# A four-layer attention, expert and recurrence kernel: first stage by batch, and job rows fetched unscaled with their weights applied by lane

## The chip, the cores and the metric

The kernel runs on one core of one Trainium2 chip. The metric is device time in microseconds (us) for one execution of the whole program. Five engines matter: PE (TensorE, matmuls), DVE (VectorE), ACT (ScalarE), POOL (GpSimd) and SP (SyncE, which here only issues DMAs). POOL issues the indirect DMAs.

## The reference, cut to what matters

```python
x = x + attention(layernorm(x), W)      # 4 x 512 tokens of 128, 16 heads of 8
x = x + ffn(layernorm(x))               # 2 of 8 experts, hidden 352
x = x + hgrn(layernorm(x))              # convolutions of 4 taps, gated recurrence
x = x + ffn(layernorm(x))               # the same experts

# attention: q, k, v, and log_g = log_sigmoid(gates) from one projection; log_G = cumsum(log_g)
Z = 2 * log(abs(q @ k.T) + 1e-7) + log(scale) + log_G[t] - log_G[s]     # causal
P = exp(Z - rowmax(Z)); y = (P @ v) / sum(P)
# ffn: scores = softmax(x @ gate_w.T); top 2 by scores + bias
routed = x[token_idx] * top_score
out[token_idx] += (silu(routed @ w1[e]) * (routed @ w3[e])) @ w2[e]
```

## The kernel before

The program is written by hand as five instruction streams, one per engine; each engine runs its own in order, and semaphores (`s_...`) join them. Tokens stand in 16 tiles of 128, four to a batch.

**Front** (up to about 55 us). x is loaded whole, normed in halves of two batches (`norm_stats_half`, `norm_root_half`, `norm_apply_half`, L149 to L179), turned on PE and projected (`proj_tensor`, L523, L529). ACT takes q, k, v and the gate columns z out of PSUM. The gates go in two halves through ACT (abs, exp, ln), DVE (`lg` L596, sums, parts `G3`, differences L616) and PE. So that abs(score) squared stays in range, q is multiplied by a factor `fs` made from the largest abs(q) and abs(k) of a batch: DVE reduces along the row (`mx`, L633), POOL over the partitions (`bound_pool`, L497, a PARTITION_ALL_REDUCE), DVE makes the factor (`bound_scale_vector`, L639 to L644). q and k are split into three bf16 parts each (`parts_vector`), stored to DRAM and loaded as stacks QS and KS of 102 rows (`stack_sync`), so that one bf16 matmul gives a float score.

**Heads** (about 55 to 250 us). 64 heads `hh` stand in 16 groups `G` of four, four groups per batch, and 80 steps `U`, five per group. In a step PE makes scores (L742) and gate differences (L765, L767); DVE takes abs of them to A (L837); ACT makes E = exp(difference) (L893, a ring of four tiles: E of head hh waits for `s_PD >= hh-3`) and PP = square (L884); POOL multiplies PP by E (L933) once per head and makes decayed values `vp` (L685) for the next batch in six pieces; PE sums (L781, L795), ACT and PE turn the sums (L805), DVE combines them (L857 to L861). The routing of the first job group stands in steps 59 to 71 (the table `IN_HEADS`).

**Jobs** (the rest). Each ffn is two groups of 23 jobs (`JOBS`), 92 in all; `m` is the group, `hf` its half of the tokens. A job is 128 lanes of one expert. Rows scaled by their weight (`scale_scalar`, L1125, 16 ACT copies per group in two bursts of eight) are stored to `scaled_rows`; POOL fetches a job's rows (L1287), PE turns them (L1343) and makes both products (L1373, L1376), ACT silu (L1447), DVE `hid` (L1514), PE the last product (L1389), ACT `ysb` (L1454), POOL writes rows out (L1295). The preparation of the next group stands between job slots (`IN_FIRST`, `IN_LATER`). It makes `injob` and `injobid` on DVE (L1200, L1202, 368 columns), `inlane` (L1208), and PE's 16 matmuls `number` (L1105) that give each lane of each job its token.

Of the kernel before, what the change touches and what calls it, by code (L numbers as in the profile page):

```python
# [65 lines left out]
def build(nc, x, W, Wi, Wf, Wg, conv_i, conv_f, gnw, Wo, gate_w, ebias, w1, w2, w3, out):  # L66
# [3 lines left out]
    xs_d = [nc.dram_tensor(f"scaled_rows{m}", [HT * TOPK * P, C], F32, kind="Internal").ap() for m in range(4)]  # L70
# [4 lines left out]
    with ExitStack() as ctx:  # L75
# [33 lines left out]
        xs = xT[:, :].rearrange("p (i k c) -> p i k c", i=HT, k=TOPK)  # L109
# [7 lines left out]
        s_x = sem("s_x")  # L117
# [33 lines left out]

        def batch(b):
            return slice(TB * b, TB * b + TB)

        def norm_stats_half(hf):

            v = nc.vector
            t = slice(HT * hf, HT * hf + HT)
            for i in range(HT * hf, HT * hf + HT):
                ins = v.bn_stats(st6[:, i, :], xt[:, i, :])  # L160
            link(ins)
            for i in range(HT * hf, HT * hf + HT):
                ins = v.bn_aggr(mv[:, i, :], st6[:, i, :])
            link(ins)
            v.tensor_scalar(lnv[:, t], mv[:, t, 1], LN_EPS, None, ADD).then_inc(s_var, 1)

        def norm_root_half(hf):

            g = nc.gpsimd
            t = slice(HT * hf, HT * hf + HT)  # L170
            g.wait_ge(s_var, hf + 1)
            g.tensor_tensor(lnr[:, t], lnv[:, t], mhalf[:, :], ALU.pow).then_inc(s_std, 1)

        def norm_apply_half(hf):
            v = nc.vector
            v.wait_ge(s_std, hf + 1)
            for i in range(HT * hf, HT * hf + HT):
                v.tensor_scalar(xh[:, i, :], xt[:, i, :], mv[:, i, 0:1], lnr[:, i:i + 1], SUB, MUL).then_inc(s_norm, 1)

# [8 lines left out]
        def norm_sums(n, b):  # L188

            v = nc.vector  # L190
            if n == 1:
                v.wait_ge(s_xa, b + 1)
# [17 lines left out]
        def norm_root(n, b):  # L210

            g = nc.gpsimd
            g.wait_ge(s_var, 2 + NORMS.index((n, b)) + 1)
# [66 lines left out]
        injobid = sb("injobid", [P, TOPK * HT, 2, JOBS], BF16)  # L280
        idf = sb("idf", [P, JOBS])
# [56 lines left out]
        G3 = E[:, 0, 0:3 * TB * H].bitcast(BF16).rearrange("p (b i k h) -> p b i k h", b=2, i=TB, k=3)  # L338
# [26 lines left out]
        s_store = sem("s_store")  # L365
        s_stack = [sem("s_stack0"), sem("s_stack1")]
# [1490 lines left out]
```

## Time and profile before

| what | value |
|---|---|
| median of 3 runs | 602.78 us (601.86 to 604.3) |
| profiled execution, its span | 602.3 us |
| PE busy | 470.7 us, 78% |
| ACT, DVE | 334.9 and 334.1 us, 56% and 55% |
| POOL | 305.8 us, 51% |
| DMA queues | 43.52 MB, mean 72 GB/s |

The span is first to last instruction of one profiled execution; no time beside the span is given for that execution. The busy share says how long an engine had an instruction in it, not that it set the pace. Register, branch and semaphore instructions are not counted, and a DMA's issue neither.

### The profile page before, as it was taken

The numbers are of one execution on the slowest core, as the hardware profiler recorded it, in microseconds if no ns is written. First come the engines' busy times: TensorE is split into PE (matmuls) and PEld (weight loads), VectorE is DVE, ScalarE is ACT, GpSimd is POOL, SyncE is SP. The second block draws the span as 40 slices with busy tenths as digits, with TensorE's granted clock in tenths as the row PEclk, the third lists the DMA queues.
The fourth block names the chain that finished last, engine by engine and source line by source line (L and its number), as shares of the span: only waits on it lengthen the run. The fifth ranks groups of instructions, "written<-read, shape, count | busy, mean of one in ns | idle before, by whom it ended". The sixth has DMA issues, their size and how long they took to land. (4 is left out here: it accounts for less than half of the span.)

```text
span 602.3 us, 11488 instructions
## 1 busy us (share of the span) xinstructions
PE 470.7 (78%) x3813; PEld 332.8 (55%) x3813; DVE 334.1 (55%) x786; ACT 334.9 (56%) x656; POOL 305.8 (51%) x323
## 2 busy tenths in 40 slices
PE   2745998889989688789885897994789876779891
PEld 1333575556556455457564575773457664457670
DVE  4747884875885898232561276746366737032121
ACT  1553895876796766635652355465356445334350
POOL 3102573564473326837637475743565842566651
PEclk9985695977798676899998799998799988798896
DMA  5065064153165910201311311112311112241213
GB/s 143 6 142 99 7 156 83 42 120 69 23 151 174 196 74 10 56 23 43 73 65 47 95 41 40 29 35 87 110 35 32 38 30 87 59 125 42 47 37 118
DMA packets 36563, 43.52 MB, mean 72 GB/s; under 512 B 5996, under 2 KB 31492, under 8 KB 36484
## 3 DMA queue, kind: packets, MB, share of 16 engines
q1 hardware_dynamic: 30620, 30.72, 20.1%
q0 software_dynamic: 5888, 12.07, 8.1%
q8 instruction: 34, 0.56, 0.4%
q14 instruction: 21, 0.17, 0.1%
HBM read 25.91 MB, written 15.86 MB: 69 GB/s over the span
## 5 line engine op out<-in xcount | busy, mean ns | idle before, releaser
L1295 POOL DMA_INDIRECT token_out<-ysb,id_out x92 | 93.6, 1017 | 112.0 <-ACT ysb L1454 88.1
L933 POOL TENSOR_TENSOR PP<-PP,E 128x512 f32<-128x512 f32 x64 | 82.3, 1287 | 96.3 <-ACT PP L884 96.1
L1514 DVE TENSOR_TENSOR hid<-silu,ps 128x352 f32<-128x352 f32 x92 | 47.8, 520 | 147.1 <-PE ps L1376 87.9
L837 DVE TENSOR_SCALAR A<-ps 128x1024 int32<-128x1024 int32 x80 | 96.7, 1221 | 29.0 <-PE ps L742 26.5
L1287 POOL DMA_INDIRECT tiled<-scaled_rows,id_in x92 | 91.5, 995 | 26.7 <-issue 24.0
L884 ACT ACTIVATE PP<-A,feps 128x1024 f32<-128x1024 f32 x80 | 91.9, 1149 | 15.9 <-DVE A L837 15.8
L1355 ACT ACTIVATE turned<-ps 128x512 f32<-128x512 f32 (+2 forms) x104 | 56.9, 547 | 73.1 <-PE ps L1343 49.7
L1389 PE MATMUL ps<-room,turned 128*128 x552 | 82.0, 287 | 18.1 <-ACT ysb L1454 15.6
L1373 PE MATMUL ps<-room,turned 128*128 x184 | 78.7, 511 | 17.8 <-ACT silu L1447 14.0
L1389 PEld LDWEIGHTS ps<-room,turned 128*128 128x128 f32 x552 | 72.5, 200 | 21.7 <-issue 21.6
L1376 PE MATMUL ps<-room,turned 128*128 x184 | 75.6, 495 | 0.0
L742 PE MATMUL ps<-QS,KS 102*128 102x128 bf16 (+2 forms) x448 | 60.9, 283 | 10.6 <-issue 6.1
L1447 ACT ACTIVATE silu<-ps 128x352 f32<-128x352 f32 x92 | 42.5, 462 | 38.3 <-PE ps L1373 30.4
L742 PEld LDWEIGHTS ps<-QS,KS 102*128 102x128 bf16 x448 | 38.3, 114 | 29.0 <-issue 18.1
L1339 PEld LDWEIGHTS ps<-ident,hid 128*128 128x128 f32 x276 | 36.8, 147 | 31.6 <-issue 20.7
L1339 PE MATMUL ps<-ident,hid 128*128 128x128 f32 x276 | 47.7, 284 | 4.7 <-issue 2.9
L1376 PEld LDWEIGHTS ps<-room,turned 128*128 128x128 f32 x184 | 37.7, 205 | 22.5 <-issue 4.9
L1454 ACT ACTIVATE ysb<-ps 128x128 f32<-128x128 f32 x92 | 25.5, 277 | 38.6 <-remote 20.3
L893 ACT ACTIVATE E<-ps 128x512 f32<-128x512 f32 x64 | 37.8, 591 | 10.4 <-PE ps L767 10.4
L1373 PEld LDWEIGHTS ps<-room,turned 128*128 128x128 f32 x184 | 30.1, 203 | 23.4 <-issue 23.1
L781 PE MATMUL ps<-PP,vp 128*9 128x128 f32 x768 | 33.4, 330 | 2.2 <-issue 2.2
L1343 PE MATMUL ps<-ident,tiled 128*128 128x128 f32 x92 | 27.0, 294 | 10.1 <-DMA tiled<-scaled_rows,id_in 9.0
(211 smaller groups left out, 651.7 us busy)
## 6 DMA issues: line engine op xcount, KB each, us to landing
QS<-parts SPq DMA_DIRECT2D x24, 192.0 KB
KS<-parts SPq DMA_DIRECT2D x24, 192.0 KB
parts<-room SPq DMA_DIRECT2D x32, 128.0 KB, 2.4
scaled_rows<-xT SPq DMA_DIRECT2D x8, 512.0 KB
yb<-token_out SPq DMA_DIRECT2D x8, 512.0 KB, 4.0
room<-in_L_ffn_w_dram SPq DMA_DIRECT2D x2, 1408.0 KB, 9.2
tiled<-scaled_rows,id_in POOLq DMA_INDIRECT x92
token_out<-ysb,id_out POOLq DMA_INDIRECT x92
```

The source lines that it names most:

```text
L742: return pe.matmul(bank[:, col:col + width], KS[:, slot, h, P * j:P * j + P], QS[:, slot, h, t0:t0 + width], start=True, stop=True)
L837: v.tensor_scalar(A[:, U % 3, :].bitcast(I32), ps[:, bank:bank + 2, :].rearrange("p k t -> p (k t)").bitcast(I32), 0x7fffffff, None, ALU.b ...
L884: a.activation(PP[:, G % 2, 2 * p:2 * p + 2, :].rearrange("p k t -> p (k t)"), A[:, U % 3, :], ACT.Square, bias=feps[:, G // NG:G // NG + ...
L933: g.tensor_tensor(w, w, E[:, hh % 4, :], MUL).then_inc(s_PD, 1)
L1287: g.indirect_dma_start(rows[:, J % ROWS, :], None, xs_d[m], bass.IndirectOffsetOnAxis(ap=id_in[:, m % 2, s:s + 1], axis=0)).then_inc(s_row ...
L1295: g.indirect_dma_start(yr_d[m], bass.IndirectOffsetOnAxis(ap=id_out[:, m % 2, s:s + 1], axis=0), ysb[:, J % OUTS, :], None).then_inc(s_ret ...
L1339: ins = pe.transpose(ps[:, BK_R, P * c:P * c + P], hid[:, J % 2, P * c:P * c + P], ident[:, :])
L1355: a.activation(turned[:, n % 2, c0:c1, :].rearrange("p c l -> p (c l)"), ps[:, BK_R, P * c0:P * c1], ACT.Copy).then_inc(s_t, 1)
L1373: pe.matmul(ps[:, BK_A, 0:HID], turned[:, n % 2, 3, :], w13[:, bass.ds(e, 1), 0, :].squeeze(1), start=True, stop=True).then_inc(s_AB, 1)
L1376: pe.matmul(ps[:, BK_B + J % 2, 0:HID], turned[:, n % 2, 3, :], w13[:, bass.ds(e, 1), 1, :].squeeze(1), start=True, stop=True).then_inc(s_ ...
L1389: ins = pe.matmul(ps[:, BK_Y, 0:P], turned[0:hw, n % 2, c, :], w2s[0:hw, bass.ds(e, 1), c, :].squeeze(1), start=(c == 0), stop=(c == len(H ...
L1514: v.tensor_tensor(hid[:, J % 2, 0:HID], silu[:, J % 2, :], ps[:, BK_B + J % 2, 0:HID], MUL).then_inc(s_hid, 1)
```

## The change

First part: the front goes by batch. x of batch 0 is loaded ahead of the weights and each batch has a semaphore; norms go by batch; keys are projected before queries; values are copied after z. The bf16 parts of batch 0's keys are made and stored while the bound is found (`first_parts_vector`), and the stack of the first four heads is loaded first (`first_stack_sync`). Gates go in units of batch 0 and of batches 1 to 3. POOL writes the rows of ones beside the gate keys (`key_ones_pool`). The bound goes by batch; those of batches 2 and 3 stand in the heads (`LATE_BOUNDS`, `LATE_BOUNDS_POOL`, `LATE_SCALES`).

Second part: `scale_scalar` goes. SP stores the normed rows themselves (`rows_sync`, 256 KB per batch), the gather takes them by token, and the weight of each lane of each job is made as `score`: four small operations of DVE at `weigh`, three products of 368 columns (`parts`), 16 PE matmuls of 69 columns and a reduce (`scores`). silu takes it as its scale and hid multiplies by it.

```diff
         def proj_sync():
             for b in range(B):
-                sp.dma_start(xt[:, ...], x_rows[:, ...]).then_inc(s_x, 16)
-            sp.dma_start(Wrows[:, :, :], ...).then_inc(s_w, 16)
...
+                sp.dma_start(xt[:, ...], x_rows[:, ...]).then_inc(s_x[b], 16)
+                if b == 0:
+                    sp.dma_start(Wrows[:, :, :], ...).then_inc(s_w, 16)
...
-        def bound_pool(hf):
+        def bound_pool(b):
             g = nc.gpsimd
-            g.wait_ge(s_mx, 4 * (hf + 1))
-            b2 = slice(2 * hf, 2 * hf + 2)
-            g.partition_all_reduce(mxa[:, b2, :]..., mx[:, b2, :]..., P, ReduceOp.max).then_inc(s_mxa, 1)
+            g.wait_ge(s_mx, 2 * (b + 1))
+            g.partition_all_reduce(mxa[:, b, :], mx[:, b, :], P, bass.bass_isa.ReduceOp.max).then_inc(s_mxa, 1)
+            g.wait_ge(s_mxa, b + 1)
...
+        GATE_UNITS = ((0,), (1, 2, 3))
+        LATE_BOUNDS = {9: (2, 0), 10: (2, 1), 11: (3, 0), 12: (3, 1)}
+        LATE_SCALES = {17: 2, 18: 3}
+        LATE_BOUNDS_POOL = {11: 2, 12: 3}
...
         def heads_vector():
-            v.wait_ge(s_vz, 2 * B)
-            for k in (BK_OFF, BK_DIA):
-                v.memset(ps[:, k, :], 0.0).then_inc(s_zb, 1)
...
+                if U in (1, 2):
+                    v.memset(ps[:, (BK_OFF, BK_DIA)[U - 1], :], 0.0).then_inc(s_zb, 1)
+                if U in LATE_BOUNDS:
+                    bound_vector(*LATE_BOUNDS[U])
+                if U in LATE_SCALES:
+                    bound_scale_vector(LATE_SCALES[U])
...
         def heads_pool():
                     prepare_heads_pool(hh)
+                    if hh in LATE_BOUNDS_POOL:
+                        bound_pool(LATE_BOUNDS_POOL[hh])
...
-        def scale_scalar(m, part2):
-            for i in range(TB * part2, TB * part2 + TB):
-                for k in range(TOPK):
-                    ins = a.activation(xs[:, i, k, :], xh[:, HT * hf + i, :], ACT.Copy, scale=wts[:, k, i:i + 1])
-            ins.then_inc(s_scaled, 1)
...
+            if stage == "scores":
+                pe.wait_ge(s_scin, 3 * (m + 1))
+                for r in range(TOPK * HT):
+                    ins = pe.matmul(ps[:, BK_X, 0:3 * JOBS], inlane[:, r, :], injobsc[:, r, :, :]..., ...)
...
+            if stage == "parts":
+                for k in range(3):
+                    v.tensor_tensor(injobsc[:, :, k, :], injob[:], bc(wpart[:, k, :]..., wide), MUL).then_inc(s_scin, 1)
+            if stage == "scores":
+                v.wait_ge(s_scp, m + 1)
+                v.tensor_reduce(score[:, hf, :], ps[:, BK_X, 0:3 * JOBS]..., AX.X, ADD).then_inc(s_sc, 1)
...
-            a.activation(silu[:, J % 2, :], ps[:, BK_A, 0:HID], ACT.Silu).then_inc(s_silu, 1)
+            if s == 0:
+                a.wait_ge(s_sc, m + 1)
+            a.activation(silu[:, J % 2, :], ps[:, BK_A, 0:HID], ACT.Silu, scale=score[:, m % 2, s:s + 1]).then_inc(s_silu, 1)
...
-            v.tensor_tensor(hid[:, J % 2, 0:HID], silu[:, J % 2, :], ps[:, BK_B + J % 2, 0:HID], MUL).then_inc(s_hid, 1)
+            v.scalar_tensor_tensor(hid[:, J % 2, 0:HID], ps[:, BK_B + J % 2, 0:HID], score[:, m % 2, s:s + 1], silu[:, J % 2, :], MUL, MUL)
```

How it stands on the engines. Each row is a line, an operation and its tiles; a bare ISA row is the configuration instruction that stands on POOL where it goes from its ordinary operations to the reduce over partitions or back. First POOL in the heads, from head 9 (`PP` is the product with E, `vp` the decayed values of batch 1), before:

```order
L933 TENSOR_TENSOR PP<-PP,E 128x512 [waits s_Q,s_E]
L685 TENSOR_TENSOR vp<-va,dec 128x144
L933 TENSOR_TENSOR PP<-PP,E 128x512 [waits s_Q,s_E]
L685 TENSOR_TENSOR vp<-va,dec 128x144
L933 TENSOR_TENSOR PP<-PP,E 128x512 [waits s_Q,s_E]
```

And now, from head 11 on (L1026 is L933 of before, L763 is L685, L545 the reduce over partitions):

```order
L1026 TENSOR_TENSOR PP<-PP,E 128x512 [waits s_Q,s_E]
L545 ISA
L545 ISA mxa<-mx 128x2 [waits s_mx]
L763 ISA
L763 TENSOR_TENSOR vp<-va,dec 128x144 [waits s_mxa]
L1026 TENSOR_TENSOR PP<-PP,E 128x512 [waits s_Q,s_E]
L545 ISA
L545 ISA mxa<-mx 128x2 [waits s_mx]
L1026 ISA
L1026 TENSOR_TENSOR PP<-PP,E 128x512 [waits s_Q,s_E,s_mxa]
L1026 TENSOR_TENSOR PP<-PP,E 128x512 [waits s_Q,s_E] x9
```

Two reduces stand between the products of heads 11, 12 and 13, each between two configuration rows; the second one's way back stands ahead of the product of head 13.

DVE in the heads around steps 16 to 19, before (A is the abs of the scores, `tmp` and YS the combination of group 2):

```order
L857 TENSOR_TENSOR tmp<-ps,rowf 128x108 [waits s_OT]
L837 TENSOR_SCALAR A<-ps 128x1024 [waits s_Q,s_S]
L860 COPY YS<-ps 128x36 [waits s_Y,s_OT]
L861 TENSOR_TENSOR YS<-ps,tmp 128x3x36 [waits s_dve]
L837 TENSOR_SCALAR A<-ps 128x1024 [waits s_Q,s_S,s_Y]
L837 TENSOR_SCALAR A<-ps 128x1024 [waits s_Q,s_S] x2
```

And now (L921 is L837 of before; L700 to L705 make the factor of one batch):

```order
L921 TENSOR_SCALAR A<-ps 128x1024 [waits s_Q,s_S]
L952 COPY YS<-ps 128x36 [waits s_Y,s_OT]
L953 TENSOR_TENSOR YS<-ps,tmp 128x3x36 [waits s_dve]
L700 TENSOR_SCALAR mxa<-mxa 128x2 [waits s_mxa,s_Y]
L701 TENSOR_TENSOR fs<-mxa 128x1 [waits s_dve]
L702 TENSOR_SCALAR fs<-fs 128x1 [waits s_dve]
L703 RECIPROCAL fs<-fs 128x1 [waits s_dve]
L704 TENSOR_SCALAR fs<-fs 128x1 [waits s_dve]
L705 TENSOR_SCALAR feps<-fs 128x1 [waits s_dve]
L921 TENSOR_SCALAR A<-ps 128x1024 [waits s_Q,s_S]
L700 TENSOR_SCALAR mxa<-mxa 128x2 [waits s_mxa]
L701 TENSOR_TENSOR fs<-mxa 128x1 [waits s_dve]
L702 TENSOR_SCALAR fs<-fs 128x1 [waits s_dve]
L703 RECIPROCAL fs<-fs 128x1 [waits s_dve]
L704 TENSOR_SCALAR fs<-fs 128x1 [waits s_dve]
L705 TENSOR_SCALAR feps<-fs 128x1 [waits s_dve]
L921 TENSOR_SCALAR A<-ps 128x1024 [waits s_Q,s_S] x2
```

Two times six small operations, the first of each waiting for POOL's reduce, now stand ahead of A of step 18 and of step 19.

DVE at the end of the front, before (gate rows L623 and L625, factor L639 to L644, PSUM cleared L830, first A):

```order
L640 TENSOR_TENSOR fs<-mxa 128x2 [waits s_dve]
L641 TENSOR_SCALAR fs<-fs 128x2 [waits s_dve]
L642 RECIPROCAL fs<-fs 128x2 [waits s_dve]
L643 TENSOR_SCALAR fs<-fs 128x2 [waits s_dve]
L644 TENSOR_SCALAR feps<-fs 128x2 [waits s_dve]
L623 CAST room<-ps 48x512 [waits s_gTp]
L625 TENSOR_SCALAR room<-room 48x512 [waits s_gT]
L830 MEMSET ps 128x512 [waits s_vz]
L830 MEMSET ps 128x512
L837 TENSOR_SCALAR A<-ps 128x1024 [waits s_S]
```

And now (gate rows L685 and L687, differences L678 and L680, factor of batch 1 L700 to L705):

```order
L685 CAST room<-ps 48x512 [waits s_gTp]
L687 TENSOR_SCALAR room<-room 48x512 [waits s_gT]
L678 TENSOR_TENSOR dec<-Ct,Gt 128x3x16
L678 TENSOR_TENSOR dec<-Ct,Gt 128x3x32
L678 TENSOR_TENSOR dec<-Ct,Gt 128x3x48
L680 TENSOR_TENSOR rowf<-Gt,Ct 128x3x48
L700 TENSOR_SCALAR mxa<-mxa 128x2 [waits s_mxa]
L701 TENSOR_TENSOR fs<-mxa 128x1 [waits s_dve]
L702 TENSOR_SCALAR fs<-fs 128x1 [waits s_dve]
L703 RECIPROCAL fs<-fs 128x1 [waits s_dve]
L704 TENSOR_SCALAR fs<-fs 128x1 [waits s_dve]
L705 TENSOR_SCALAR feps<-fs 128x1 [waits s_dve]
L921 TENSOR_SCALAR A<-ps 128x1024 [waits s_S]
L733 TENSOR_SCALAR room<-room,fs 128x512
L921 TENSOR_SCALAR A<-ps 128x1024 [waits s_S]
L929 MEMSET ps 128x512 [waits s_vz]
L921 TENSOR_SCALAR A<-ps 128x1024 [waits s_S]
L929 MEMSET ps 128x512
```

The gate rows of the last two batches, the differences and the factor stand in a row ahead of the first A; the clearing of PSUM stands behind the second and the third.

## Rows read from the trace of the kernel before

**Rows 1.** The page: span, then busy us of each engine.

```profile
span 602.3 us, 11488 instructions
...
PE 470.7 (78%) x3813; PEld 332.8 (55%) x3813; DVE 334.1 (55%) x786; ACT 334.9 (56%) x656; POOL 305.8 (51%) x323
```

**Rows 2.** Busy us and clock by stretch (PEclk after the five engines).

```profile
40.00:55.00 15.00, 3.84 (x22) 2.56 (x22) 7.78 (x27) 6.10 (x12) 2.73 (x7) 0.54 0.62 115
...
92.00:107.00 15.00, 14.22 (x137) 8.85 (x138) 7.81 (x11) 8.63 (x12) 4.40 (x4) 0.54 0.38 68
```

**Rows 3.** POOL's timeline, heads 11 to 13: start us, us, engine, line; in brackets idle, releaser.

```profile
83.11 1.27 POOL L933 TENSOR_TENSOR PP<-PP,E 128x512 f32<-128x512 f32 x1 [0.20 <-ACT PP L884]
84.34 0.43 POOL L685 TENSOR_TENSOR vp<-va,dec 128x144 f32<-128x144 f32 x1
86.16 1.27 POOL L933 TENSOR_TENSOR PP<-PP,E 128x512 f32<-128x512 f32 x1 [1.38 <-ACT PP L884]
87.69 1.29 POOL L933 TENSOR_TENSOR PP<-PP,E 128x512 f32<-128x512 f32 x1 [0.25 <-ACT PP L884]
```

**Rows 4.** POOL's timeline, the front.

```profile
23.79 0.39 POOL L497 PARTITION_ALL_REDUCE mxa<-mx  x1 [6.05 <-DVE mx L633]
...
24.40 0.29 POOL L459 TENSOR_SCALAR_AFFINE_SELECT trib<-trib 128x128 bf16<-128x128 bf16 x1
31.53 0.14 POOL L480 IOTA iom<- 128x8 f32 x1 [6.84 <-issue]
...
39.91 0.39 POOL L497 PARTITION_ALL_REDUCE mxa<-mx  x1 [7.25 <-ACT z L573]
48.70 2.43 POOL L685 TENSOR_TENSOR vp<-va,dec 128x144 f32<-128x144 f32 x6 [8.40 <-ACT dec L588]
```

**Rows 5.** ACT's timeline, the exp (E) of head 17.

```profile
96.83 0.60 ACT L893 ACTIVATE E<-ps 128x512 f32<-128x512 f32 x1 [0.29 <-PE ps L767]
```

**Rows 6.** DVE's timeline, heads' step 19.

```profile
89.66 1.23 DVE L837 TENSOR_SCALAR A<-ps 128x1024 int32<-128x1024 int32 x1 [1.25 <-PE ps L742]
```

**Rows 7.** PE's timeline, first scores and first sums of batch 1.

```profile
92.78 1.01 PE L742 MATMUL ps<-QS,KS 102*128 102x128 bf16 x6 [2.17 <-issue]
...
102.07 2.32 PE L781 MATMUL ps<-PP,vp 128*9 128x128 f32 x40
```

**Rows 8.** Groups of DVE, shapes apart: busy us, mean ns, idle before.

```profile
L1514 DVE TENSOR_TENSOR hid<-silu,ps 128x352 f32<-128x352 f32 x92 | 47.8, 520 | 147.1 <-PE ps L1376 87.9 <-ACT silu L1447 43.7 <-remote 7.8
```

**Rows 9.** DVE's timeline, the front.

```profile
6.43 1.64 DVE L160 BATCH_NORM_STATS2 st<-xt 128x6 f32<-128x128 f32 x8 [6.43 <-DMA xt<-in_L_attn_a_x_dram]
...
43.87 0.29 DVE L596 SCALAR_TENSOR_TENSOR lg<-z,az 128x128 f32<-128x128 f32 x1 [4.10 <-ACT az L582]
...
48.38 0.68 DVE L623 CAST room<-ps 48x512 bf16<-48x512 f32 x1
...
52.38 1.03 DVE L830 MEMSET ps<- 128x512 f32 x2
54.67 1.23 DVE L837 TENSOR_SCALAR A<-ps 128x1024 int32<-128x1024 int32 x1 [1.26 <-PE ps L742]
```

**Rows 10.** One line's instructions: ACT's scaled copies.

```profile
L1125 ACT ACTIVATE xT<-xh,wts x64: 379/387/402, 204.7 to 506.0; 128x128 f32<-128x128 f32 x64
```

**Rows 11.** DVE's timeline, hid beside ACT's bursts.

```profile
409.85 0.52 DVE L1514 TENSOR_TENSOR hid<-silu,ps 128x352 f32<-128x352 f32 x1 [2.92 <-ACT silu L1447]
...
506.73 0.52 DVE L1514 TENSOR_TENSOR hid<-silu,ps 128x352 f32<-128x352 f32 x1 [1.65 <-ACT silu L1447]
```

**Rows 12.** One line's instructions: DVE's product of 368 columns.

```profile
L1202 DVE TENSOR_TENSOR injobid<-injob,idlo x4: 541/542/1489, 214.7 to 503.4; 128x368 bf16<-128x368 bf16 x4
```

**Rows 13.** Groups of ACT, the same view.

```profile
L1447 ACT ACTIVATE silu<-ps 128x352 f32<-128x352 f32 x92 | 42.5, 462 | 38.3 <-PE ps L1373 30.4 <-issue 3.7 <-remote 1.8
...
L251 ACT ACTIVATE xT<-ps 128x512 f32<-128x512 f32 x16 | 9.6, 602 | 11.8 <-PE ps L242 11.8
...
L1621 ACT ACTIVATE ui<-ps,cw 128x512 f32<-128x512 f32 x4 | 2.8, 690 | 0.4 <-PE ps L1606 0.2
```

More of the change, by code:

```diff
@@ L116, in build @@
         s_const = sem("s_const")
-        s_x = sem("s_x")
+        s_x = [sem(f"s_x{b}") for b in range(B)]
         s_w = sem("s_w")
@@ L475, in const_pool @@
             triangle(negmask, ALU.is_ge, NEG, 0, [[0, TB], [1, P]], -1)
-            norm_root_half(1)
+            for b in range(1, B):
+                norm_root(0, b)
             bound_pool(0)
+            key_ones_pool(False)
             part1(trib, 1.0)
@@ L1016, in build @@
                     'turn1': 57, 'logits': 58,
-                    'softmax': 59, 'exp': 60, 'top': 61, 'first': 62, 'second': 63, 'ranks': 64, 'weigh': 64, 'scale0': 65,
-                    'scale1': 66, 'slots': 65, 'spread': 66, 'spread2': 67, 'high': 67, 'lanes0': 67, 'lanes1': 68, 'number': 69,
-                    'ids': 70, 'experts': 71, 'sums2': 71, 'moments2': 73, 'apply2': (77, 78), 'turn2': 80}
+                    'softmax': 59, 'exp': 60, 'top': 61, 'first': 62, 'second': 63, 'ranks': 64, 'weigh': 64, 'slots': 65, 'spread': 66, 'spread2': 67, 'high': 67, 'lanes0': 67, 'lanes1': 68, 'parts': 69, 'number': 69,
+                    'ids': 70, 'experts': 71, 'scores': 72, 'sums2': 71, 'moments2': 73, 'apply2': (77, 78), 'turn2': 80}
         FIRST_FETCH = 58
@@ L1022, in build, with later @@
         IN_FIRST = {'stats': 4, 'apply': 5, 'turn': 6, 'logits': 7, 'softmax': 8, 'exp': 8, 'top': 9, 'first': 10, 'second': 11,
[L1023 to L1027 removed]
+                    'ranks': 12, 'weigh': 12, 'slots': 13, 'spread': 14, 'lanes': (15, 16), 'number': 17,
+                    'parts': 17, 'ids': 17, 'experts': 18, 'scores': 18, 'taps': 19}
+        def later(first):
             at = {'add x': (0, 1), 'stats x': (1, 2), 'apply x': (2, 3), 'turn x': (3, 4), 'project': (4, 6), 'taps': (4, 6),
@@ L1224, in prepare_vector @@
                 v.tensor_copy(job_expert[:, hf, :], jobf[:, :]).then_inc(s_job, 1)
-        VECTOR_STAGES = ("softmax", "top", "first", "second", "weigh", "slots", "spread", "spread2", "lanes0", "lanes1", "ids", "experts")
+        VECTOR_STAGES = ("softmax", "top", "first", "second", "weigh", "slots", "spread", "spread2", "lanes0", "lanes1", "parts", "ids", "experts", "scores")
         def prepare_heads_tensor(U):
@@ L1231, in prepare_heads_tensor @@
                     turn_x_tensor(1, b)
-            for stage in ("logits", "ranks", "number"):
+            for stage in ("logits", "ranks", "number", "scores"):
                 if U == IN_HEADS[stage]:
@@ L1243, in prepare_heads_scalar @@
                     norm_scalar(b, IN_HEADS[f"apply{b}"].index(U))
-            for k in range(2):
-                if exp and U == IN_HEADS[f"scale{k}"]:
-                    scale_scalar(0, k)
             for b in range(3):
@@ L1437, in between_tensor @@
                 return
-            for stage in ("logits", "ranks", "number"):
+            for stage in ("logits", "ranks", "number", "scores"):
                 if s == at[stage]:
@@ L1502, in between_scalar @@
                 prepare_scalar(m + 1, "high")
-            for k in range(2):
-                if s == at["scale"][k]:
-                    scale_scalar(m + 1, k)
         def mix_vector(J):
@@ L1753, in _ @@
             sp.wait_ge(s_fill, 64)
-            for n in range(2 * B):
+            first_stack_sync()
+            for n in range(1, 2 * B):
                 if n == 2 * B - 1:
@@ L1785, in _ @@
             proj_scalar(0)
-            proj_scalar(1)
             gates_scalar(0)
-            proj_scalar(2)
-            proj_scalar(3)
+            values_scalar(0)
+            for b in range(1, B):
+                proj_scalar(b)
+                values_scalar(b)
             gates_scalar(1)
```

439 lines of the change are left out of this document (269 added, 170 removed).

## The prediction

> **What bounds the kernel now.** I read the page first: a span of 602.3 us in which PE is busy for 470.7 and no other engine for much over half [rows 1]. PE sets the pace over most of the span, but "busy" counts matmuls at the low clock too, so what a stage costs was read from the timelines. Second came the stretches: from 40 to 55 us and from 92 to 107 PE was granted 0.54 of its clock [rows 2], near its lower level of 1.2 GHz; the first of these is the front, where PE was busy for 3.84 of 15 us. Third came POOL's timeline in front and heads, since the order shows new rows there: in the heads it has little slack around head 12 (idle 1.38 and 0.25 us ahead of the two products) [rows 3], and idle of 6 to 8 us stands in the front wherever it goes between its reduce over partitions and its ordinary operations [rows 4]. Fourth came ACT, DVE and PE around 90 to 102 us, to see which work waits for those products [rows 5 to 7], and last the jobs: hid waits 87.9 us for PE and 43.7 for silu [rows 8], the second being partly the two bursts of scaled copies per group.
>
> **The change, first part: the front.** DVE starts on x at 6.43 us, when the last of four loads is in, and clears its gates `lg` of the second half at 43.87; the first A of the heads comes at 54.67, 10.80 later [rows 9]. With a semaphore per batch the first load should be in at about 4.3 (estimate: two thirds of 6.43, since the fixed part doesn't shrink). Followed through the order (norms per batch, root on POOL, keys ahead of queries, gate columns ahead of values), that brings lg of batches 1 to 3 to 40.9 if PE's last projections run at the high clock and 44.3 if at the low one; I take 42.6, a gain of 1.3. Behind lg the path grows. Three batches' gate rows stand in a row, each with PE's turn and a cast of 0.68 and their hand-overs, about 1.4 (48.38 is one cast [rows 9]); before, they interleaved with differences and factor. Adding some 0.9 for differences, 1.5 for the factor's six operations, 1 for wider operations, and taking off the clearing (1.03) and the 1.26 that A waited behind it [rows 9], I get 11.65 for 10.80. A comes 0.45 earlier; the clearing then lies between A's of steps 1 and 2 where DVE has idle time, and the early stack and the missing DMAs for ones give back some tenths. I take **-1.0** and keep -4 to +1. POOL's front is longer by three memsets and is done before 53, so it isn't last.
>
> **Bounds in the heads.** The four reduces of DVE at steps 9 to 12 are over 512 columns each, under one A of 1.23 over 1024 [rows 6], and lie in DVE's waits for PE (1.25 ahead of A at step 19 is one of them): nothing. The POOL part is the large term. The order shows two reduces, behind the products of heads 11 and 12, each with a configuration row ahead and one behind it. What these cost:
> - Towards the reduce: 6.05 idle in one place and 7.25 in the other [rows 4]. Both may be DVE's or ACT's work that it waited for, so this is 0 to 6.05.
> - Back to ordinary operations: IOTA began at 31.53, 6.84 after the operation ahead of it, and the view puts that down to "issue": it waited for nothing [rows 4]. TENSOR_TENSOR behind the second reduce sat idle 8.40, at most partly covered by `dec` [rows 4]. An AFFINE_SELECT directly behind the first reduce, without such a row ahead, sat for nothing (24.40 against 24.18) [rows 4], so it is the configuration that costs, not the reduce.
> I take 6.05 and 6.84, the nearest rows. Nothing covers them: POOL runs in order, and the inputs (mx at step 12) are there. The chain, by the times of before: product of head 11 ends 83.11 + 1.27 = 84.38 [rows 3]. Reduce 84.38 + 6.05 + 0.39 = 90.82; + 6.84 + 0.43 (vp) + 1.27 = 99.36 (head 12's product, 87.43 before); + 6.05 + 0.39 = 105.80; + 6.84 + 1.27 = 113.91 for head 13's, which ended at 88.98.
>
> Who waits: E is a ring of four, so ACT's exp of head 17 needs head 13's product; it began at 96.83 [rows 5] and now at 113.9, 17.1 later. DVE's factor of batch 3 stands ahead of A of step 19 and needs the second reduce: 105.80 + 1.5 = 107.3 against 89.66 [rows 6]. What is queued behind it is all of DVE, the A's above all; PE fills what banks are free and stops. PE's sums at 102.07 [rows 7] stand behind the differences of head 19, which need the exp of head 17: 113.91 + 0.60 + about 1.1 = 115.6, **+13.5**. It is less than 17 since PE waited there anyway, 2.17 idle ahead of the scores at 92.78 [rows 7], and then ran slowly. Idle PE loses its clock: 0.54 in the stretch behind such a wait [rows 2]. Three or so us of matmul work at half the clock adds 1.5. Nothing is caught up later: behind 107 us ACT, DVE and PE follow each other as before. Term: **+15**, bounds 0 (nothing paid) and +23 (8.40 for each way back, and more at the low clock).
>
> The Trainium skill, GPSIMD Engine Reference, section 2.1 (Instruction dispatch), has this cost: the first call to a kernel freshly loaded on GpSimd pays about 6 us for its code, measured 5.95, and no row of the profile shows it. By that figure four loads are, as an estimate, 23.8 us of POOL for my 25.8. The trace agrees with the size (6.84). If the rule meant only the first call ever, the heads' loads would be free; that is the second rival.
>
> **Second part, job rows.** What goes: 64 copies of 0.387 us, in two bursts per group [rows 10]. Where hid stood behind a burst it waited 2.92 and 1.65 [rows 11]; three groups stand between jobs and their six waits behind bursts, less what hid waits anyway, sum to 9.2 us. That is the upper gain. What comes, per group: four small operations (0.8), three products of 368 columns at 0.54 (1.49 for one that ran beside POOL) [rows 12] and a reduce (0.3), 2.7 to 5.6 of DVE, of which little is covered because hid is late in just these slots; 16 matmuls of 69 columns, about 0.5 more on PE, and less overlap with the burst's other work. With 0.5 hidden, three groups cost 3 x 2.7 = 8.1 of the 9.2: **-1.1**, bounds -9 and +3. silu with a scale: 0.690 against 0.602 for a 512-column copy [rows 13], some 0.09 x 92, and about as much less on hid; both lie under PE, since hid mostly waits for PE [rows 8] and silu too, 30.4 of 38.3 idle [rows 13]. Uncovered on silu's share only, it would be up to 3. The gather waits for a store two operations earlier and was not last: nothing.
>
> For the first group, in the heads: 1.6 of DVE's idle behind the bursts goes, 0.8 + 1.6 + 0.3 come: **+1.1**, bounds -2 and +4.
>
> **The sum.** -1.0 + 15 + 1.1 - 1.1 = +14. The profiled span is 602.3; 616.3 after. The median of the runs is 602.78, 0.5 above that span, so **616.8**.
>
> **The rivals.** (1) *The way to the reduce is free, only the way back is paid.* The 6.05 and 7.25 may be plain waits for inputs; against it, nothing in the trace forbids that, but both directions have the same configuration row. Then head 13's product ends at 101.8, 12.1 earlier than above; the exp of head 17 follows, and sums begin at about 104 to 105. With the low clock that is +3.5 to +7 for +15: about **607**. (2) *The code stays loaded after the first time.* For it: each direction's one clean row is a first time, the second ones were covered by waits. Against it: the configuration rows are issued anew each time, and the 8.40 behind the second reduce is not shorter. The term is then near 0, and the sum -1.0 + 1.1 - 1.1: **601.8**. (3) *Faster*, the other side: as (2), and the jobs recover the full 9.2 because products and scores hide under PE; 602.8 - 1 + 1 - 9 = **594**. It decides only if the four configurations cost under some 8 us together; with them in full it gives about 609, in my range. (4) *Longer*: the ways back at 8.40 and DVE's 368-column products at 1.49 put it at 624 to 628.
>
> **How the numbers follow.** Forecast 0.68, (1) 0.09, (2) 0.10, (3) 0.07, (4) 0.06. Below 603 lie most of (2) and all of (3), above 624 lies (4): range 603 to 624. The likeliest case alone has 609 to 622. This kernel's measurement tells 0.5% (3 us) from no change. Faster by more: (3) and a little of (2), 0.10. Within: most of (2), 0.09. Slower: 0.81.
>
> **What would show it.** In the heads, POOL idle of 6 to 7 us ahead of each of four rows (two reduces, one vp, one product) between about 80 and 115; DVE idle ahead of the factor at steps 17 and 18; ACT idle ahead of the exp of head 17 of over 10; PE's stretch from 95 to 115 mostly empty and at 1.2 GHz. First A at 53 to 55. In the jobs the 2.9 waits gone, and each group's preparation not shorter. I am wrong if the first reduce in the heads starts within 1 us of the product ahead of it, or if the first A comes before 50; right in size but for another reason if the loss lies in the jobs.

## The result, and the profile after

The change makes the kernel slower: a median of 618.94 us of four runs (614.76 to 620.21), 1.0277 times the kernel before (95% interval 1.0221 to 1.0332). The forecast was 616.8 in 603 to 624. Three of the four runs of before in that ratio are those of the first table. On the chips of the later runs the kernel before takes more, a median of 608, and on one of them, run in turn beside it, the same change came out at 1.0213 (1.0161 to 1.0266), some 13 us; the two intervals overlap. The profiled execution has a span of 618.4, 16.1 over that of before:

```profile
span 618.4 us, 11599 instructions
...
PE 480.8 (78%) x3877; PEld 338.1 (55%) x3877; DVE 351.7 (57%) x832; ACT 325.6 (53%) x580; POOL 310.4 (50%) x331
```

No engine's busy time grew by 16 us but DVE's, by 17.6 [rows 1]; its largest parts are in the jobs (the groups below), where the kernel lost nothing by the marks further down. Where the loss arises, the engines stand idle. POOL's timeline from the product of head 11 to that of head 13 (start us, us, engine, line; in brackets the idle ahead):

```profile
82.33 1.28 POOL L1026 TENSOR_TENSOR PP<-PP,E 128x512 f32<-128x512 f32 x1 [0.58 <-ACT PP L978]
89.61 0.37 POOL L545 PARTITION_ALL_REDUCE mxa<-mx  x1 [5.99 <-issue]
99.00 0.42 POOL L763 TENSOR_TENSOR vp<-va,dec 128x144 f32<-128x144 f32 x1 [9.03 <-issue]
99.40 1.25 POOL L1026 TENSOR_TENSOR PP<-PP,E 128x512 f32<-128x512 f32 x1
106.58 0.37 POOL L545 PARTITION_ALL_REDUCE mxa<-mx  x1 [5.93 <-issue]
113.88 7.88 POOL L1026 TENSOR_TENSOR PP<-PP,E 128x512 f32<-128x512 f32 x6 [6.92 <-issue]
```

Six rows, and 27.87 us of idle in four pieces, each released by "issue": the profile shows no other engine that POOL waited for. The six products in the last row follow each other as one block: what they need was there when their turn came. Head 13's product starts at 113.88, where it had started at 87.69 [rows 3]. Now who waited. DVE's timeline, the factors of batches 2 and 3:

```profile
90.08 0.17 DVE L700 TENSOR_SCALAR mxa<-mxa 128x2 f32<-128x2 f32 x1 [3.85 <-POOL mxa L545]
...
106.99 0.17 DVE L700 TENSOR_SCALAR mxa<-mxa 128x2 f32<-128x2 f32 x1 [14.63 <-POOL mxa L545]
```

ACT's timeline, where the exp of head 17 stands at 115.22 for 96.83 [rows 5]. ACT first waits 15.28 for an A, and so for DVE's factor behind the second reduce, and then 3.25 more for head 13's product: the wait for the product ends last, at 115.22.

```profile
109.30 1.15 ACT L978 ACTIVATE PP<-A,feps 128x1024 f32<-128x1024 f32 x1 [15.28 <-DVE A L921]
...
115.22 0.60 ACT L987 ACTIVATE E<-ps 128x512 f32<-128x512 f32 x1 [3.25 <-POOL PP L1026]
```

PE's timeline, scores of step 20 and the first sums of batch 1:

```profile
109.33 1.03 PE L827 MATMUL ps<-QS,KS 102*128 102x128 bf16 x6 [15.35 <-DVE A L921]
...
116.95 2.75 PE L870 MATMUL ps<-PP,vp 128*9 128x128 f32 x48
```

The sums stand at 116.95 for 102.07 [rows 7]. Four stretches by busy time and clock, one of the front (for later) and three around POOL's waits from 90 us on (us; PE, PEld, DVE, ACT and POOL busy; then the granted clock, the DMA engines' share, GB/s):

```profile
20.00:40.00 20.00, 14.37 (x52) 8.62 (x50) 10.65 (x33) 8.47 (x19) 5.92 (x17) 0.79 0.43 118
90.00:99.00 9.00, 1.47 (x11) 0.67 (x11) 2.11 (x7) 1.63 (x2) 0.00 (x0) 0.69 0.63 130
101.00:107.00 6.00, 0.00 (x0) 0.00 (x0) 0.01 (x1) 0.00 (x0) 0.37 (x1) 0.50 0.00 0
107.00:114.00 7.00, 4.67 (x26) 3.10 (x27) 6.06 (x12) 2.67 (x3) 0.12 (x1) 0.50 0.00 1
```

From 101 to 107 us nothing ran but POOL's reduce of 0.37 and 0.01 of DVE, and PE is at its lower clock, 0.50, when work comes back.

Three marks split the 16.1 us between the two traces: A of step 8, of step 24 and of step 56, counted on DVE's line of A. Up to step 8 the change gains 2.43 (71.57 to 69.14), from there to step 24 it loses 17.31 (34.25 to 51.56), to step 56 nothing (70.78 and 70.82), to the first hid 2.2 (75.76 and 77.96), and over the 92 jobs it gains 0.97 (333.35 and 332.38). In the jobs the groups are (busy us, mean ns, idle before and its releasers):

```profile
L1565 ACT ACTIVATE silu<-ps,score 128x352 f32<-128x352 f32 x92 | 50.8, 553 | 45.1 <-PE ps L1488 35.0 <-issue 6.1 <-remote 2.9
```

```profile
L1629 DVE SCALAR_TENSOR_TENSOR hid<-ps,score,silu 128x352 f32<-128x352 f32 x92 | 53.6, 582 | 140.8 <-ACT silu L1565 64.0 <-PE ps L1491 58.5 <-issue 9.4
...
L1320 DVE TENSOR_TENSOR xT<-injob,wpart 128x368 bf16<-128x368 bf16 x12 | 5.8, 537 | 0.0
```

silu has grown from 462 to 553 ns, as forecast (0.09), and hid from 520 to 582, where the prediction's "about as much less on hid" has it shrink. hid's idle has hardly changed as a sum (140.8 for 147.1) but moved from PE to silu [rows 8].

The profiles of two kernels below (`bounds_in_front` and `both_merged`) are of disturbed executions, over 1.5% above the fastest of the same kernel, and are read only up to step 24.

### The profile page after: what moved, and what is told of

The parts are those of the page before. It is cut to its first block, busy times and chain, and to the rows that moved or that the text cites. A ratio compares the mean times of both kernels' runs of the same rounds, so it can differ in the third digit from the quotient of the medians.

```text
span 618.4 us, 11599 instructions
## 1 busy us (share of the span) xinstructions
PE 480.8 (78%) x3877; PEld 338.1 (55%) x3877; DVE 351.7 (57%) x832; ACT 325.6 (53%) x580; POOL 310.4 (50%) x331
## 4 chain that ended last, share of the span: by engine, by line
PE 49%; DVE 17%; issue 13%; ACT 9%; another core or an unknown queue 5%; DMA 3%; POOL 2%; SPq 0%; ACTq 0%; POOLq 0%; DVEq 0%
PE ps L1488 8%; PE ps L1491 7%; PE ps L1504 7%; PE ps L870 4%; PE ps L1454 4%; DVE A L921 3%; PE ps L827 3%; ACT PP L978 3%; PE ps L852 2%; PE ps L854 2%; PE ps L1458 2%; DMA tiled<-normed_rows,id_in 2%; ACT E L987 1%; PE ps L571 1%
## 5 line engine op out<-in xcount | busy, mean ns | idle before, releaser
L1410 POOL DMA_INDIRECT token_out<-ysb,id_out x92 | 92.1, 1001 | 111.4 <-ACT ysb L1572 93.3
L1629 DVE SCALAR_TENSOR_TENSOR hid<-ps,score,silu 128x352 f32<-128x352 f32 x92 | 53.6, 582 | 140.8 <-ACT silu L1565 64.0
L1026 POOL TENSOR_TENSOR PP<-PP,E 128x512 f32<-128x512 f32 x64 | 82.8, 1297 | 92.3 <-ACT PP L978 85.1
L921 DVE TENSOR_SCALAR A<-ps 128x1024 int32<-128x1024 int32 x80 | 96.5, 1219 | 17.6 <-PE ps L827 14.8
L1402 POOL DMA_INDIRECT tiled<-normed_rows,id_in x92 | 91.7, 996 | 27.3 <-issue 24.2
L1491 PE MATMUL ps<-room,turned 128*128 x184 | 75.7, 495 | 0.0
L1565 ACT ACTIVATE silu<-ps,score 128x352 f32<-128x352 f32 x92 | 50.8, 553 | 45.1 <-PE ps L1488 35.0
L827 PEld LDWEIGHTS ps<-QS,KS 102*128 102x128 bf16 x448 | 38.2, 114 | 43.6 <-DVE A L921 24.2
```

What stands on the lines that cost most here:

```text
L827: return pe.matmul(bank[:, col:col + width], KS[:, slot, h, P * j:P * j + P], QS[:, slot, h, t0:t0 + width], start=True, stop=True)
L921: v.tensor_scalar(A[:, U % 3, :].bitcast(I32), ps[:, bank:bank + 2, :].rearrange("p k t -> p (k t)").bitcast(I32), 0x7fffffff, None, ALU.b ...
L1026: g.tensor_tensor(w, w, E[:, hh % 4, :], MUL).then_inc(s_PD, 1)
L1402: g.indirect_dma_start(rows[:, J % ROWS, :], None, rows_d[m], bass.IndirectOffsetOnAxis(ap=id_in[:, m % 2, s:s + 1], axis=0)).then_inc(s_r ...
L1410: g.indirect_dma_start(yr_d[m], bass.IndirectOffsetOnAxis(ap=id_out[:, m % 2, s:s + 1], axis=0), ysb[:, J % OUTS, :], None).then_inc(s_ret ...
L1491: pe.matmul(ps[:, BK_B + J % 2, 0:HID], turned[:, n % 2, 3, :], w13[:, bass.ds(e, 1), 1, :].squeeze(1), start=True, stop=True).then_inc(s_ ...
```

## The experiments

In what follows a kernel's time is given by its ratio to the kernel before on the same chip, and by marks in its trace. "Steps 8 to 24" is the time from A of step 8 to A of step 24: 34.25 us before, 51.56 with the change.

**All bounds in the front** (`bounds_in_front`). Is the loss POOL's four switches? POOL's reduces of batches 2 and 3 go to the front, and with them the four reduces of DVE that feed them:

```diff
-        LATE_BOUNDS = {9: (2, 0), 10: (2, 1), 11: (3, 0), 12: (3, 1)}
-        LATE_BOUNDS_POOL = {11: 2, 12: 3}
+        LATE_BOUNDS = {}
+        LATE_BOUNDS_POOL = {}
...
-            bound_pool(1)
+            for b in (1, 2, 3):
+                bound_pool(b)
...
-            bound_vector(1, 0)
-            bound_vector(1, 1)
+            for b in (1, 2, 3):
+                bound_vector(b, 0)
+                bound_vector(b, 1)
```

> The changed kernel with the bounds of batches 2 and 3 found in the front: DVE's four reduces stand behind those of batch 1, POOL's three reduces over partitions directly behind one another with one configuration row ahead and one behind; the factors of batches 2 and 3 stay on DVE at steps 17 and 18. Theory (the four switches of POOL in the heads, 5.99 + 9.03 + 5.93 + 6.92 us idle, are the loss): step 20's A comes 15 to 17 us earlier than in the changed kernel, first A within 1 us of 52.93, the span 601 to 603. Rival (DVE's factor ahead of A and its hand-overs are the loss, the switches run beside it): the span stays above 608. Second rival (the loss moves into the front, where POOL's decayed values now come later): first A or the first sums 3 us or more later than in the changed kernel.

Ratio 0.9803 (0.9717 to 0.9890), median 600.25 for 608.16. Steps 8 to 24 take 33.05, and A of step 20 comes 16.8 us earlier than in the changed kernel, inside the range given. The loss is gone; DVE's two factors still stand at steps 17 and 18, so they aren't what costs. The first A stood at 54.43, 1.50 later than in the changed kernel and outside the 1 us given; the clock granted from 20 to 40 us was 0.74 there and 0.79 in the changed kernel (see the last experiment). The median of the runs, 600.25, is near the 601 to 603 given for the span, and under the rival's 608.

**An ordinary operation in the same place** (`ordinary_in_heads`). The reduces, DVE's too, stay in the front as above, and what POOL's made is handed on by POOL where the reduces had stood:

```diff
             bound_pool(1)
+            for b in (2, 3):
+                g.wait_ge(s_mx, 2 * (b + 1))
+                g.partition_all_reduce(mxb[:, b, :], mx[:, b, :], ...).then_inc(s_mxb, 1)
...
-                        bound_pool(LATE_BOUNDS_POOL[hh])
+                        b = LATE_BOUNDS_POOL[hh]
+                        g.tensor_tensor(mxa[:, b, :], mxb[:, b, :], zeros[:, 0:2], ADD).then_inc(s_mxa, 1)
+                        g.wait_ge(s_mxa, b + 1)
```

> As the kernel with all bounds in the front, but the two partition reduces of batches 2 and 3 write a tile of their own there, and an ordinary TENSOR_TENSOR of 2 columns on POOL hands it on behind the products of heads 11 and 12, with the same waits that the reduces had in the changed kernel. Theory (it is the switch of POOL's code, not the place, the wait or the order): within 1 us of the kernel with all bounds in the front, idle ahead of the small operations under 1 us. Rival (the place and the waits cost): 3 us or more above it.

Ratio 0.9842 (0.9766 to 0.9917), the same as the kernel above within the intervals, which are too wide to tell the 1 us of the theory from the 3 of the rival (by ratio it is 2.4 us above, by medians 1.6 below); the traces tell them apart. POOL's timeline:

```profile
81.52 0.20 POOL L1036 TENSOR_TENSOR mxa<-mxb,zeros 128x2 f32<-128x2 f32 x1
81.80 0.43 POOL L769 TENSOR_TENSOR vp<-va,dec 128x144 f32<-128x144 f32 x1
83.33 1.27 POOL L1032 TENSOR_TENSOR PP<-PP,E 128x512 f32<-128x512 f32 x1 [1.10 <-ACT PP L984]
84.56 0.19 POOL L1036 TENSOR_TENSOR mxa<-mxb,zeros 128x2 f32<-128x2 f32 x1
84.88 1.29 POOL L1032 TENSOR_TENSOR PP<-PP,E 128x512 f32<-128x512 f32 x1
```

Same place, same waits, no idle ahead of either. So neither the place, the wait nor DVE's factors cost; the switch does. Steps 8 to 24 take 30.39: against this kernel, which differs from the change in the switches and in where DVE's four reduces stand, the change loses 21.2. The four reduces are some 0.3 of that: from step 8 to 17, ahead of POOL's switches, the changed kernel takes 15.46 and this one 15.14.

**One visit for two** (`one_visit`).

```diff
-        LATE_BOUNDS_POOL = {11: 2, 12: 3}
+        LATE_BOUNDS_POOL = {12: (2, 3)}
...
-                        bound_pool(LATE_BOUNDS_POOL[hh])
+                        for b in LATE_BOUNDS_POOL[hh]:
+                            bound_pool(b)
```

> The changed kernel with both late reduces behind the product of head 12, so that POOL goes to its reduce and back once and not twice. Theory (each direction costs 6 to 9 us on POOL, in series): product of head 13 starts at 98 to 101 (113.88 in the changed kernel), and the span falls by 12 to 15, to 604 to 607. Rival (the cost hangs on each reduce, not on the switch): still two idle stretches of 6 us or more, span above 612.

Ratio 0.9985 (0.9945 to 1.0025), profiled span 604.2. POOL's timeline:

```profile
90.64 0.83 POOL L545 PARTITION_ALL_REDUCE mxa<-mx  x2 [5.91 <-issue]
99.03 7.89 POOL L1026 TENSOR_TENSOR PP<-PP,E 128x512 f32<-128x512 f32 x6 [7.56 <-ACT PP L978]
```

Two reduces directly behind one another share one way there and one way back: the cost hangs on the switch, not on the reduce. Head 13's product starts at 99.03, inside the range given. Steps 8 to 24 take 38.91, 8.5 over the kernel with the ordinary operation: 13.5 us of POOL's idle cost 8.5, and the second visit, with 14.4 of idle, costs the other 12.7. That the first finds some slack on POOL and the second little is the reading of these sums, not tried by itself. (The 7.56 is put down to ACT; head 13's square on ACT had to be done by then, and if it came last, the way back is shorter than 7.56.)

**Two reduces in the kernel before** (`before_two_reduces`).

```diff
...
                     prepare_heads_pool(hh)
+                    if hh in (11, 12):
+                        g.partition_all_reduce(mxs[:, hh - 11, :], mx[:, hh - 9, :], P, bass.bass_isa.ReduceOp.max).then_inc(s_mxs, 1)
+                        g.wait_ge(s_mxs, hh - 10)
```

> The kernel before with two reduces over partitions added on POOL behind the products of heads 11 and 12; they write a tile that nobody reads, so DVE waits for nothing new. Theory (POOL's switches reach the rest through the products and the ring of four E tiles alone): idle of about 6, 7 to 9, 6 and 7 us on POOL, exp of head 17 at 113 to 117 (96.83 before), span +13 to +17 on the kernel before, 615 to 619. Rival (the path runs over DVE's wait for the factor): under +8.

Ratio 1.0327 (1.0259 to 1.0396), a median of 627.96 for 608.16. POOL's timeline:

```profile
96.91 0.37 POOL L938 PARTITION_ALL_REDUCE mxs<-mx  x1 [6.73 <-issue]
105.92 0.42 POOL L687 TENSOR_TENSOR vp<-va,dec 128x144 f32<-128x144 f32 x1 [8.64 <-issue]
106.32 1.25 POOL L935 TENSOR_TENSOR PP<-PP,E 128x512 f32<-128x512 f32 x1
113.34 0.37 POOL L938 PARTITION_ALL_REDUCE mxs<-mx  x1 [5.77 <-issue]
120.71 2.48 POOL L935 TENSOR_TENSOR PP<-PP,E 128x512 f32<-128x512 f32 x2 [6.99 <-issue]
```

ACT's timeline, exp of heads 16 and 17:

```profile
107.66 0.60 ACT L895 ACTIVATE E<-ps 128x512 f32<-128x512 f32 x1 [9.19 <-POOL PP L935]
...
122.05 0.60 ACT L895 ACTIVATE E<-ps 128x512 f32<-128x512 f32 x1 [12.76 <-POOL PP L935]
```

Nobody reads the result, and steps 8 to 24 still take 50.53, 16.3 over before (the changed kernel has 51.56). So POOL's late products, through the ring of four E tiles, carry the loss by themselves; DVE's wait for the factor adds little to it. The exp came at 122.05 and not at 113 to 117, and this execution's front was late by 5.25: its first A stands at 59.92, where the code is that of before [rows 9]. The kernel missed its range as a whole too, +19.8 by medians for +13 to +17, in all four runs (625.96 to 628.67). In the profiled one that is the late front; whether the other three had it isn't shown.

**The parts by themselves.** `rows_only` is the kernel before with the second part of the diff alone, `front_only` the first part alone with its bounds in the front, `front_merged` and `both_merged` have one reduce and one factor for batches 1 to 3:

```diff
-            bound_pool(1)
+            g.wait_ge(s_mx, 8)
+            g.partition_all_reduce(mxa[:, 1:4, :]..., mx[:, 1:4, :]..., P, bass.bass_isa.ReduceOp.max).then_inc(s_mxa, 1)
...
-            own = fs[:, b:b + 1]
+            bb = slice(b, 4 if b else 1)
+            own = fs[:, bb]
...
-        LATE_SCALES = {17: 2, 18: 3}
+        LATE_SCALES = {}
...
```

> The kernel before with the second part of the change alone (normed rows fetched, weights by lane). Theory (from the two traces: steps 64 to 79 lose 1.6 us, the jobs gain 0.3): 602.3 + 1.3, ratio 1.000 to 1.004. Rival (the bursts' removal pays, 9.2 us of hid's waits): ratio 0.985 to 0.990. Other rival (the products of 368 columns cost what they take, four groups): ratio 1.008 or more.

0.9961 (0.9913 to 1.0008): neither rival, and below the 1.000 to 1.004 of the theory too, which the interval just touches; a gain of 2.4 us that it doesn't quite separate from none.

> The kernel before with the first part of the change alone, bounds of batches 2 and 3 found in the front (factors still at steps 17 and 18). Theory (front gains 2.4 us up to step 8 and nothing takes it back): ratio 0.994 to 0.998, first A at 52 to 54. Rival (POOL's decayed values now wait for the switch behind three reduces): first sums later, ratio 1.000 or more.

0.9885 (0.9822 to 0.9947), 7 us, where the range given reached to 3.6 (its end, 0.994, lies in the interval). The first A at 51.72 was below the range given.

> As the kernel with the first part alone, but one reduce over partitions for batches 1 to 3 together and one factor of six operations for the three batches ahead of the heads, so that steps 17 and 18 hold nothing new. Theory: 1 to 2 us under the kernel with the first part alone (two times six operations of DVE, 1.0 us each, gone where DVE sets the pace), ratio 0.991 to 0.996. Rival (DVE has slack there): the same time as that kernel within 0.5 us.

0.9812 (0.9742 to 0.9883). Steps 8 to 20 take 20.94 and in `front_only` 22.19, so 1.25 for the factors, as expected. The ratio is below the 0.991 to 0.996 given: its step of 0.7% is more than 1.25 us, but the two intervals overlap.

> The changed kernel with one reduce for batches 1 to 3 in the front and one factor. Theory: parts add: the kernel with the merged front plus what the second part alone costs, ratio 0.995 to 1.000. Rival (the parts meet, e.g. on PE's clock or the queue of SP): off that sum by 2 us or more.

0.9815 (0.9756 to 0.9873), for 0.995 to 1.000 given: the range was worked out from gains smaller than both parts then had. It is the same as without the second part, where parts that add, as measured, would give 0.977. That difference is inside the intervals.

**The change beside the kernel before, and the merged kernel, once more; and the weights in two parts** (`change_again`, `merged_again`, `two_parts`). The first two have no edit of their own; the third has, beside the merged kernel:

```diff
-                    ins = pe.matmul(ps[:, BK_X, 0:3 * JOBS], inlane[:, r, :], ...)
+                    ins = pe.matmul(ps[:, BK_X, 0:2 * JOBS], inlane[:, r, :], ...)
...
                 link(v.tensor_copy(wpart[:, 1, :], wrest[:, :]))
-                link(v.tensor_tensor(wpart[:, 2, :], wrest[:, :], wpart[:, 1, :], SUB))
...
-                for k in range(3):
+                for k in range(2):
                     v.tensor_tensor(injobsc[:, :, k, :], ...)
...
```

> The changed kernel itself once more, beside the kernel before on one chip and in the same rounds. In the runs so far the kernel before took 602 to 604 us in its first three runs and 602 to 616 in seventeen later ones, so the first ratio may mix the two. Theory (front -3.6 us where PE has the high clock from 20 to 40 us, four switches +17 to +20, second part -2 to +1): +11 to +16 us, ratio 1.018 to 1.027. Rival (the first ratio is the effect): 1.027 or more.

1.0213 (1.0161 to 1.0266), inside the range given. The rival's 1.027 or more lies just above the interval. The first ratio, 1.0277, mixes runs of before of 602 and of 611 us; that this made it too high is likely, but the two intervals overlap. Steps 8 to 24 take 52.04, beside 51.56 in the first profile of the same kernel. POOL's four idle pieces are 6.02, 9.35, 5.99 and 7.38.

> The changed kernel with one reduce and one factor for batches 1 to 3 in the front, again, on the same chip as the changed kernel. Theory: 17 to 21 us below the changed kernel, ratio to the kernel before 0.980 to 0.988. Rival: its 0.9815 was the chip's or the hour's, and it is above 0.990 here.

0.9870 (0.9817 to 0.9924), span 593.9: 21.9 us under the changed kernel by medians (598.47 and 620.39), a little more than given.

> As the merged kernel, with the weights in two bf16 parts and not three: per group one product of 368 columns and one small operation of DVE less, and 16 matmuls of 46 columns for 69. Theory (DVE's preparation stands in the path of hid in its slots, as the prediction has it, 0.54 + 0.2 us of four groups): 2 to 4 us faster than the merged kernel. Rival (these operations lie beside PE's work, and hid waits for PE or silu anyway): the same within 1 us.

0.9796 (0.9734 to 0.9859), median 593.58, 4.9 under the merged kernel for the 2 to 4 given; span 590.1. From step 64 to the last job's hid it takes 3.5 us less than the merged kernel (50.74 + 332.05 and 51.41 + 334.91). Of that the 0.7 up to the first hid is below all the kernels with three parts (51.4 to 53.8); the 2.9 over the jobs is inside their spread from one execution to the next (330.5 to 335.5), and the intervals of the two ratios overlap. So both point to the theory and neither shows it. It has the lowest ratio of this study, by less than the intervals, and with some 16 bits of the weights kept it does slightly less exact work.

**What the front's length goes with.** The stretch from 20 to 40 us holds PE's projections. Here are, for four executions, the clock granted there and the first A behind it. The kernel before had 0.91 and 54.67, the changed kernel 0.79 and 52.93 (its row is above). The stretches of `before_two_reduces` and of `change_again`, each with its first A on DVE's timeline:

```profile
20.00:40.00 20.00, 12.56 (x50) 8.19 (x49) 12.97 (x38) 8.96 (x29) 1.91 (x12) 0.76 0.20 54
```

```profile
59.92 1.23 DVE L839 TENSOR_SCALAR A<-ps 128x1024 int32<-128x1024 int32 x1 [1.26 <-PE ps L744]
```

```profile
20.00:40.00 20.00, 12.02 (x52) 7.23 (x51) 10.58 (x33) 10.20 (x22) 5.85 (x16) 0.93 0.43 118
```

```profile
51.16 1.22 DVE L921 TENSOR_SCALAR A<-ps 128x1024 int32<-128x1024 int32 x1
```

The changed kernel itself came with either clock, 0.79 and 0.93. At 0.91 to 0.93 the front of before takes 54.5 to 54.7 (two) and the new one 50.9 to 51.7 (seven); at 0.74 to 0.79 they take 59.92 (one) and 52.9 to 54.4 (three: the changed kernel, `bounds_in_front` and `both_merged`). Compared at one clock, the front by batch gains 3 to 4 us at the high and 5.5 to 7 at the low one, the latter against a single front of before. The pair of traces, before and after, compared a high-clock front with a lower-clock one, and showed 1.74. What sets the clock of an execution isn't shown.

## Why the prediction was right, and where it was off

**The front, -1.0.** First A came at 52.93, just below the 53 to 55 given, and the gain is -1.74 in that pair. At the high clock it is -3 to -4, and by step 8 a further 0.7 (16.20 for 16.91 from the first A, perhaps since the clearing of PSUM stands elsewhere): the term was undersized by some 3 us. Two steps failed. One took the middle of 40.9 and 44.3 for lg. These weren't ends of an unknown but two clocks, and before has its own low-clock case; the trace of before was at 0.91, so the high one should have been set against it. lg stood at 40.0 to 40.8 in the seven fronts at the high clock, at 43.4 and 43.6 in the two at 0.74, and at 42.14, near the middle by luck, in this one at 0.79. The other step let the path behind lg grow from 10.80 to 11.65. Its listed terms don't give that number (10.80 less 1.03 and 1.26, with 0.9, 1.5 and 1 added, is 11.91 before anything for the gate rows), and the traces have 10.79 in this pair and 10.8 to 11.2 at the high clock: the path hardly grew.

**The bounds in the heads, +15.** The mechanism is shown, by the rows above and by `ordinary_in_heads`, `one_visit` and `before_two_reduces`: four switches in series on POOL, and E's ring hands them on. One sign came out otherwise: idle of over 10 ahead of the exp of head 17 was 3.25, since ACT had already stood 15.28 ahead of the square before it, for DVE's factor. Where the prediction has an AFFINE_SELECT directly behind the reduce, a MEMSET at 24.05 stands between; neither waited, so the reading holds. Sizes: 6.05 and 6.84 were taken, 5.99, 9.03, 5.93 and 6.92 came. The chain put the start of the first reduce at 90.4 (89.61), of the second at 105.4 (106.58), 113.9 for the exp of head 17 (115.22) and 115.6 for the sums (116.95). The term came out at 17.3 against the trace of before, and 21.2 against `ordinary_in_heads`. The second number is the larger because the trace of before had lost 3 to 4 us of its own in this stretch: it ran at a granted clock of 0.54 from 92 to 107 us [rows 2], and took 34.25 from step 8 to 24 where `rows_only`, with the same code there, took 31.30 at 0.77:

```profile
92.00:107.00 15.00, 14.12 (x169) 9.89 (x172) 11.51 (x15) 11.32 (x16) 5.62 (x5) 0.77 0.33 69
```

The prediction saw the low clock, but counted 1.5 for it on the side of after alone; what PE loses anyway in the stretch had to be taken off before's side too. DVE's four reduces, put at nothing, cost 0.3.

**The rule on code loading** (the Trainium skill, GPSIMD Engine Reference, section 2.1) gives about 6 us for a first call to a freshly loaded kernel. The traces agree for the way to the reduce, 5.52 to 6.73 in the twenty places with no wait shown; the way back took 6.83 to 9.35 in thirty such places, which the rule doesn't tell apart.

**The second part, +1.1 and -1.1.** In the heads, from step 56 to the first hid, the kernels without it take 75.7 to 75.8 (four) and those with it and three parts 77.2 to 78.0, one 81.4: +1.5 to +2.2, and +5.6 once, for +1.1 (76.6 with two parts). Over the 92 jobs the kernels without it take 333.4, 335.4, 338.4 and 340.2, those with it and three parts 330.5 to 335.5 (six profiles): some 3 us less, for -1.1. It is the size of the spread between executions, and `rows_only` as a whole gives -2.4 with an interval that reaches no gain. So the size of this term isn't settled. `two_parts` points the way of the reason given for it, that the products and small operations stand in DVE's path, but doesn't show it. The sign given did come: the wait of 2.92 ahead of hid at 409.85 [rows 11] is 0.04 at the same job of the changed kernel, though hid's waits for silu as a whole grew from 43.7 to 64.0.

**The rivals.** (1), the way to the reduce free, fell by 5.99 and 5.93 with releaser "issue". (2) and (3), code that stays loaded, fell by the same rows, and the 9.2 of (3) by the 0.9961 of `rows_only`. (4), ways back at 8.40 and over, came true for one of two.

**The sum.** -2.4 + 17.3 + 2.2 - 1.0 = 16.1 in the trace pair for +14; -4 + 21 + 1.5 - 3 = 15.5 by the controls, and 13 by the ratio on one chip. The large term has the mechanism forecast; but it was short, and so was the gain of the front, in the opposite direction, so that the sum is better than its terms. That closeness is luck.

## What to carry to other kernels

On POOL, count switches between kinds of work before you count instructions: here an instruction of 0.4 us of the other kind cost 6 us ahead and 7 to 9 behind, so such calls belong next to one another, and where POOL waits anyway; one merged reduce in the front turned a loss of 2% into a gain of 1.3 to 2%. And before two traces are subtracted, stretch by stretch, compare the granted clock of each stretch: the "cost" or "gain" of a few us may be the difference of two clocks.

## What the runs showed of the hardware that was not expected

The switch back hasn't one price. Of the thirty places in the thirteen traces where it stands with no wait shown, twenty-seven took 6.83 to 7.88 us and three took 8.64, 9.03 and 9.35. These three are the ones behind the first of two reduces in the heads; behind the second reduce it took 6.92, 6.99 and 7.38. The traffic of DMAs suggests itself, since their engines were 58 to 64% busy in the three and idle behind the second reduce, but the front speaks against it as the whole cause. There `front_only` took 7.23 (the second row) at the same share at which `change_again` took 9.35 in the heads (the first row), and the operation behind it, `vp`, is the same in both:

```profile
88.00:97.34 9.34, 1.11 (x10) 0.76 (x11) 2.11 (x7) 1.63 (x2) 0.00 (x0) 0.67 0.58 124
```

```profile
40.38:47.61 7.23, 2.90 (x12) 1.88 (x12) 3.91 (x13) 1.85 (x4) 0.00 (x0) 0.50 0.58 122
```

What lengthens it in the three stays open; no kernel here tried it.
